# Attention with normalised q and k: roots and normalisation ahead of the split of k

## The edit

In the body of every step, ScalarE calls `roots` ahead of `high_k` where it called it behind, and VectorE calls `normalise` ahead of `split_k`. The prologue keeps its order.

```diff
@@ ScalarE, body
                     exps(c, u, 0)
+                    if c.ahead(group_of(u)[1]):
+                        roots(c, u)
                     if c.ahead(u + 2):
                         high_k(c, u + 2)
-                    if c.ahead(group_of(u)[1]):
-                        roots(c, u)
@@ VectorE, body
                     if c.ahead(group_of(u)[1]):
                         reduce_squares(c, u)
+                    if c.ahead(group_of(u)[1]):
+                        normalise(c, u)
                     if c.ahead(u + 2):
                         split_k(c, u + 2)
-                    if c.ahead(group_of(u)[1]):
-                        normalise(c, u)
```

## The computation

```python
def _l2norm(t):
    n = jnp.sqrt(jnp.sum(t * t, axis=-1, keepdims=True))
    return t / jnp.maximum(n, 1e-12)
...
q = (xn @ Wq).reshape(b, n, h, dh).transpose(0, 2, 1, 3)
kv = x @ Wkv
k, v = jnp.split(kv, 2, axis=-1)
...
q = _l2norm(q) * q_scale
k = _l2norm(k) * k_scale
sim = jnp.einsum('bhid,bhjd->bhij', q, k) * SCALE
...
sim = sim + slopes * bias
sim = jnp.where(causal[None, None], -neg, sim)
attn = jax.nn.softmax(sim, axis=-1)
out = jnp.einsum('bhij,bhjd->bhid', attn, v)
...
x = x + _layernorm(attention(_layernorm(x)))
x = x + _layernorm(quantised_linear(_layernorm(x)))
```

## The kernel as it stood

| what | value |
|---|---|
| time, median of 3 runs | 755.29 us (753.64 to 759.3) |
| the profiled execution's own time | 759.05 us |
| its span in the profile | 757.4 us |
| TensorE matmul busy | 722.6 us, 95% |
| VectorE busy | 525.1 us, 69% |
| ScalarE busy | 469.6 us, 62% |
| GpSimd busy | 443.0 us, 58% |
| chain that ended last, by engine | TensorE 82%, VectorE 9%, ScalarE 3%, GpSimd 2%, issue 2% |
| mean granted TensorE clock | 0.98 |

### Profiler output for the unedited kernel

How to read it: one execution, slowest core, us unless ns; L and a number is a source line. 1 busy time by engine, 2 the same in 40 slices (tenths; PEclk the granted TensorE clock), 3 DMA queues, 4 the chain that set the end, 5 groups by cost and what they waited for, 6 DMA issues and landing times.

```text
span 757.4 us, 19929 instructions
## 1 busy us (share of the span) xinstructions
PE 722.6 (95%) x6538; PEld 536.1 (71%) x6538; DVE 525.1 (69%) x1003; ACT 469.6 (62%) x811; POOL 443.0 (58%) x1175
## 2 busy tenths in 40 slices
PE   4699999999999999999999999999999999999993
PEld 3476777877777776867778777777768776787673
DVE  6646655788657886688667886578766886558537
ACT  4546767477656767477674676567674776646531
POOL 4236675467655676457764676556764577646850
PEclk9779999999999999999999999999999999999996
DMA  6600000000100001000010001000010000000010
GB/s 152 109 2 1 18 1 3 1 3 1 37 7 0 1 0 43 0 0 1 1 43 0 0 1 42 1 0 1 0 43 0 0 1 0 30 2 1 2 29 15
DMA packets 16238, 11.19 MB, mean 15 GB/s; under 512 B 1562, under 2 KB 15402, under 8 KB 16092
## 3 DMA queue, kind: packets, MB, share of 16 engines
q1 hardware_dynamic: 15534, 8.80, 4.5%
q0 software_dynamic: 640, 1.69, 1.2%
HBM read 8.32 MB, written 2.16 MB: 14 GB/s over the span
## 4 chain that ended last, share of the span: by engine, by line
PE 82%; DVE 9%; ACT 3%; POOL 2%; issue 2%; DMA 0%; DVEq 0%; SPq 0%; POOLq 0%; ACTq 0%
PE ps_scores L883 23%; PE ps_heads L902 15%; PE ps_work L931 10%; PE ps_work L946 8%; PE ps_work L829 7%; PE ps_work L830 6%; PE ps_work L831 6%; PE ps_work L914 5%; DVE qn L1259 2%; PE ps_work L912 2%; ACT k_hi L664 1%; PE ps_work L968 1%; DVE g_h L1301 1%; DVE g_h L1304 1%; PE ps_scores L1071 1%
## 5 line engine op out<-in xcount | busy, mean ns | idle before, releaser
L528 POOL TENSOR_SCALAR_AFFINE_SELECT probs<-probs 128x128 f32<-128x128 f32 (+1 forms) x512 | 120.7, 272 | 248.6 <-ACT probs L626 247.0
L626 ACT ACTIVATE probs<-ps_scores 128x1024 f32<-128x1024 f32 (+2 forms) x192 | 170.0, 886 | 78.8 <-PE ps_scores L883 78.2
L552 POOL TENSOR_TENSOR added<-added,probs 128x258 f32<-128x258 f32 (+2 forms) x384 | 167.0, 441 | 20.1
L902 PE MATMUL ps_heads<-probs,v_sb 128*64 128x512 f32 (+4 forms) x1280 | 156.8, 388 | 0.4 <-POOL probs L528 0.4
L902 PEld LDWEIGHTS ps_heads<-probs,v_sb 128*64 128x64 f32 x1280 | 82.1, 136 | 81.1 <-issue 70.3
L542 POOL TENSOR_TENSOR added<-probs 128x386 f32<-128x386 f32 x128 | 115.2, 921 | 0.0
L883 PE MATMUL ps_scores<-q_hi,k_hi 64*128 64x512 f32 (+4 forms) x640 | 104.6, 323 | 0.1
L649 ACT ACTIVATE r_s<-ps_work 128x512 f32<-128x512 f32 x64 | 38.3, 598 | 106.5 <-PE ps_work L914 106.4
L1242 DVE TENSOR_REDUCE ss<-sq 128x16 f32<-128x1024 f32 x64 | 78.0, 1218 | 27.8 <-ACT sq L638 27.7
L883 PE MATMUL ps_scores<-q_lo,k_hi 64*128 64x512 f32 (+4 forms) x640 | 93.8, 289 | 0.0
L883 PE MATMUL ps_scores<-q_hi,k_lo 64*128 64x512 f32 (+4 forms) x640 | 93.4, 288 | 0.0
(11 more groups left out here) (176 smaller groups left out, 1406.2 us busy)
## 6 DMA issues: line engine op xcount, KB each, us to landing
x_in<-in_L_attn_x_dram SPq DMA_DIRECT2D x8, 256.0 KB, 3.1
x<-in_L_attn_x_dram SPq DMA_DIRECT2D x8, 256.0 KB, 3.0
out_dram<-g_s SPq DMA_DIRECT2D x7, 256.0 KB, 2.4
heads<-in_L_attn_Wkv_dram SPq DMA_DIRECT2D x2, 512.0 KB, 5.0
k_rows<-in_krows_dram POOLq DMA_DIRECT2D x2, 493.9 KB, 13.7
heads<-in_L_attn_Wq_dram SPq DMA_DIRECT2D x1, 512.0 KB, 6.5
wout_sb<-in_L_attn_Wout_dram SPq DMA_DIRECT2D x1, 512.0 KB, 9.3
k_rows<-in_krows_dram POOLq DMA_DIRECT2D x2, 164.6 KB, 8.1
```

The lines of the kernel that those rows point to most:

```text
L528: last = pool.affine_select(out=tk, in_=tk, compare_op=ALU.is_ge, fill=0.0, base=0, pattern=[[1, width]], channel_multiplier=-1)
L552: pool.tensor_tensor(a[:, at:], a[:, at:], p[:, PCOL[kt]:PCOL[kt] + QN[kt]], ALU.add) \
L626: act.activation(probs_sb[v % 2][:, :, p0:p0 + CW[j]], ps_scores[:, k % 4:k % 4 + 2, 0:CW[j]], ACT.Exp) \
L902: mm = pe.matmul(ps_heads[HALF[half], Q0[kt]:], v_sb[:, kt, h0:h0 + DH], probs[u % 2][half][:, PCOL[kt]:PCOL[kt] + QN[kt]], start=(kt == 0 ...
```

## A guess before measuring

TensorE, busy 95% of the span, was taken to bound the kernel. 755.3 us plus 4.8 us lost at the row sums minus 2.5 us won in steps 4 and 6 made 757.6 us; predicted 757.5 us, range 751 to 763 us.

## Measured

Slower: a run takes 1.2% more time than it did.

The changed kernel takes 764.24 us (median of 4 runs, 763.12 to 768.34) against 755.32 us before (median of 4). The ratio is 1.0124, with a 95% interval of 1.0093 to 1.0154: slower by 1.2%. The profiled execution of the changed kernel took 764.98 us, with a span of 763.4 us.

A forecast was written before the change was run, and what follows sets the result against it.

The forecast's parts named there:

- The loss in each step: Row-sum weight load no longer hidden as the bank comes just in time: 0.1 us in six steps, eight batches, 4.8 us.
- Step 5: Counted among the six steps (0 to 3, 5, 7) whose row sums lose an estimated 0.1 us each.
- Step 4: TensorE waits 0.25 us for the low part of x, ending VectorE's queue; 0.15 us won, in seven batches.
- Step 6: The turn of the quantised tile waits 0.23 us for the normalisation; 0.2 us of it won, in seven batches.
- a rival: Loss comes from ScalarE's order: high part of k and second exponential 0.3 us later; near 764 us, no chance given.

## Review

### Why the prediction was wrong

The prediction was 757.5 us with a range of 751 to 763 us, and the kernel took 764.24 us. Its mechanism was right in the main. TensorE bounds the kernel. A batch has eight steps, 0 to 7, and in each TensorE weighs the values with the probabilities and then needs a bank of PSUM for the row sums of the probabilities. VectorE frees that bank when it has written the low part of k, and the change puts that write behind a normalisation of 1.2 us. The wait for the bank is the main cause of the loss: in the changed kernel the row sums' first weight load starts 2.54 us after the weighing's start, released by the low part of k, and it started at 2.28 us before. With the new order only in steps 0 to 3 and 7, five of the seven steps in which TensorE goes straight from the weighing to the row sums, the kernel took 762.99 us, 7.8 us more than before, and each of these steps was 0.26 to 0.33 us longer. With only VectorE's order changed, which frees the bank 0.6 us later still, it took 796.99 us. With only ScalarE's order changed, these five steps were as before to 0.01 us, and the kernel took 764.82 us by step 6 alone, which became 1.09 us longer. With TensorE's other work (the value tiles, the output projection, the turns of x) put ahead of the row sums in both kernels, the same change won 14.0 us.

- **The loss in each step was sized at 0.1 us; it measured 0.26 us.** This is the term that failed. The prediction held the new end of the low part of k (2.41 us after the weighing's start) against the recorded end of the weighing (2.45 us) and concluded that the bank comes just in time. But TensorE takes up the row sums ahead of that end: before the change the first weight load stood at 2.28 us and the first matmul at 2.31 us. The load starts 0.06 us after the low part of k is done (336.42 to 336.48 us), so the bank was wanted at 2.22 us. Against that, the prediction's own figure of 2.41 us gives 0.19 us. The other 0.07 us is the way through ScalarE. From the end of VectorE's sum of the squares to the start of the normalisation the prediction had 0.63 us (333.49 to 334.12 us), 0.46 us of it for the two roots; it measured 0.70 us, with 0.03 us ahead of the roots and 0.21 us behind them (334.39 to 334.60 us). The prediction's own terms, 0.1 us each way, would have made 0.66 us of it.
- **Step 5 was counted like the others; it lost 0.61 us.** There the roots wait for VectorE's reduction and the high part of k waits behind the roots. The timeline of the changed kernel:

```profile
353.98 1.21 DVE L1242 TENSOR_REDUCE ss<-sq 128x16 f32<-128x1024 f32 x1
...
354.90 2.45 PE L902 MATMUL ps_heads<-probs,v_sb 128*64 128x512 f32 x20
355.22 0.22 ACT L642 ACTIVATE ln_ss<-ss 128x16 f32<-128x16 f32 x1 [0.39 <-DVE ss L1242]
...
357.03 0.68 DVE L1270 TENSOR_TENSOR k_lo<-ps_work,k_hi 128x512 fp32r<-128x512 f32 x1
...
357.76 0.20 PEld L912 LDWEIGHTS ps_work<-probs,ones 128*64 128x64 f32 x4 [0.50 <-DVE k_lo L1270]
```

  The reduction starts 0.92 us before the weighing; in the kernel before it started 1.26 us before it. So the roots idle 0.39 us, all that follows them is 0.3 us later than in the other steps, and the row sums load at 2.86 us. The timeline suggests why the reduction is late: in step 4 the row sums are late, ScalarE takes their root ahead of the high part of x, and VectorE, which waits 0.64 us for the high part of the other copy of x, the one for q (0.27 us before), is late from there on. With the change left out of steps 4, 5 and 6, step 5 was as before; no run isolated this last link.
- **Step 4 was to win 0.15 us, and won 0.13 us** (10.42 to 10.29 us). The size came out, but the working did not, and that is luck. A wait of 0.25 us for the low part of x was to go, and the late row sums were to take 0.1 us of it. The rows:

```profile
347.14 0.20 PEld L912 LDWEIGHTS ps_work<-probs,ones 128*64 128x64 f32 x4 [0.16 <-DVE k_lo L1270]
...
350.05 0.69 DVE L1223 TENSOR_TENSOR xlnT_lo<-ps_work,xlnT_hi 128x512 fp32r<-128x512 f32 x1 [0.23 <-ACT xlnT_hi L677]
```

  From the weighing's start at 344.61 us, the row sums load 0.25 us later than before here too (2.53 us instead of 2.28 us), and the old wait swallows the whole of that. What is won is that the low part of x starts at 5.44 us instead of 5.56 us. VectorE was to be done with the normalisation and the low part of k 0.3 us sooner per step; the prediction's own figures give 0.22 us (336.16 and 335.94 us), and step 3 measured 0.15 us (2.63 and 2.48 us after the weighing's start). With only ScalarE's order changed, where VectorE is done later and not sooner, step 4 won 0.14 us as well: there VectorE's first instruction of the quantising took 0.69 us instead of 1.07 us. Why is open.
- **Step 6 was to win 0.2 us, and won 0.30 us** (10.96 to 10.66 us). Here TensorE goes from the weighing to a turn that needs the bank of the normalisation, and it starts that turn 2.38 instead of 2.68 us after the weighing's start. With the change in this step alone the kernel took 754.01 us, 1.2 us less than before, and the interval of the ratio ends at 0.9993. The mechanism was right, and the size on the low side.
- **The sum.** For one batch the prediction had 0.6 us lost (six steps) and 0.35 us won. The changed kernel's timeline has 1.27 us lost in steps 0 to 3 and 7, 0.61 us in step 5, and 0.43 us won in steps 4 and 6: 1.45 us, where 0.25 us was forecast.

The Trainium skill, page "TensorE: Matmul & The Clock Gate", section "Architectural detail: the array is 16× 32×32, not 1× 128×128", says that TensorE's queue can pull a weight load ahead of matmuls in flight. The trace agrees with it: the load of the row sums stood 0.17 us ahead of the weighing's recorded end before the change, and in the changed kernel, where it had to wait, load and first matmul start together at 336.48 us. The load is not all of it, though: before the change the row sums' first matmul, at 335.84 us, also stood 0.14 us ahead of the weighing's recorded end.

The Trainium skill, page "Perfetto Trace Analysis", section "Summary: the profiler window per engine type", says that the record of a VectorE or ScalarE instruction leaves out the way of its signal and the start of its own prefetch. The 0.10 and 0.21 us between a ScalarE record's end and the VectorE record that waited for it can be such time; no run here parts it into the two.

### What to carry to other kernels

When two results of one engine change places, ask for each which instruction of the bounding engine waits for it, and at what moment that instruction could first start. For TensorE that moment is its first weight load, which stood 0.17 us ahead of the recorded end of the matmuls before it here, and slack is counted back from there. An order that is right in one step of a pipeline can be wrong in the others: here it pays clearly only in the one step where TensorE's next work needs the bank that the normalisation frees (0.30 us in step 6). And putting an instruction that waits for another engine ahead of one that doesn't makes the second wait as well, which cost 1.09 us in one step where that other engine was late, when ScalarE's order alone was changed.

### What the runs showed that I had not expected

- With only ScalarE's order changed the kernel was as slow as with the whole change (764.82 and 764.24 us), by one step instead of six. A total that fits a rival is no evidence for it until the steps are looked at one by one.
- From the end of the second root, a small activation of 0.21 us, to the normalisation that waited for it, the traces show 0.21 us (334.39 to 334.60 us), twice the 0.10 us from the high part of k to its low part. So the end of one record and the start of the one that waits for it are not a fixed time apart.
- With the row sums moved in between two value tiles of three products each, the six products held TensorE 2 x 0.89 us instead of 1.57 us, 0.21 us more with nothing waiting on a bank.
